# Experts stage: loops written out, router and masks of the next group formed among the expert matmuls, expert weights loaded in four pieces

**Profile.** How to read it: one execution, slowest core, us unless ns; L and a number is a source line. 1 busy time by engine, 2 the same in 40 slices (tenths; PEclk the granted TensorE clock), 3 DMA queues, 4 the chain that set the end, 5 groups by cost and what they waited for, 6 DMA issues and landing times. The chain is left out here.

```text
span 4890.7 us, 92857 instructions
## 1 busy us (share of the span) xinstructions
PE 4313.6 (88%) x33986; PEld 2679.3 (55%) x33986; DVE 2434.9 (50%) x6853; ACT 2702.5 (55%) x4720; POOL 2428.0 (50%) x2035
## 2 busy tenths in 40 slices
PE   7965798978599999999999999977999797999799
PEld 4532344643166666666666666654666454666455
DVE  2346453336344444444444444306898333888532
ACT  3443001217288888888888888834777212777411
POOL 0013000336099999989999999952222221222232
PEclk8888899989599999999999999979999899999899
DMA  1111212227402222222211222032110211111211
GB/s 61 51 56 48 69 40 66 69 77 272 46 8 26 26 29 28 24 24 24 24 24 24 24 24 24 2 115 89 39 37 27 64 52 53 36 40 33 71 52 48
DMA packets 293819, 237.73 MB, mean 49 GB/s; under 512 B 105720, under 2 KB 277528, under 8 KB 290072
## 3 DMA queue, kind: packets, MB, share of 16 engines
q1 hardware_dynamic: 293400, 232.22, 20.0%
HBM read 155.07 MB, written 76.68 MB: 47 GB/s over the span
## 5 line engine op out<-in xcount | busy, mean ns | idle before, releaser
L1834 POOL TENSOR_TENSOR mla_low<-mla_prob 128x896 bf16<-128x896 f32 (+2 forms) x1152 | 1700.2, 1505 | 214.4 <-ACT mla_prob L1940 191.8
L1940 ACT ACTIVATE mla_prob<-mla_scores 128x1024 f32<-128x1024 f32 (+2 forms) x1152 | 1095.0, 956 | 271.1 <-PE mla_scores L2011 214.0
L1851 DVE CUSTOM_DVE_ANT_0 mla_larger<-mla_mx,mla_above 128x512 f32<-128x512 f32 (+1 forms) x1152 | 718.4, 632 | 869.8 <-PE mla_mx L1974 785.9
L2033 PE MATMUL mla_op<-mla_vs,mla_prob 128*128 128x49 bf16 x7104 | 661.4, 187 | 46.6 <-DMA mla_kd<-kd_d 26.2
L1930 ACT ACTIVATE mla_above<-mla_md 128x512 f32<-128x512 f32 x1024 | 610.8, 597 | 152.9 <-PE mla_md L1964 64.3
L2011 PE MATMUL mla_scores<-mla_qs,mla_ks 99*128 99x512 bf16 (+3 forms) x2304 | 680.5, 370 | 6.0 <-ACT mla_prob L1940 6.0
L2035 PE MATMUL mla_op<-mla_vs,mla_low 128*128 128x49 bf16 x7104 | 650.8, 185 | 0.0
L2033 PEld LDWEIGHTS mla_op<-mla_vs,mla_prob 128*128 128x128 bf16 x7104 | 542.8, 98 | 155.5 <-DMA mla_kd<-kd_d 34.8
L2035 PEld LDWEIGHTS mla_op<-mla_vs,mla_low 128*128 128x128 bf16 x7104 | 473.8, 98 | 200.4 <-issue 6.9
L2362 POOL TENSOR_TENSOR win_rn<-win_ssm,win_half 128x16 f32<-128x16 f32 x64 | 186.4, 2913 | 677.5 <-DVE win_ssm L2388 677.5
L1974 PE MATMUL mla_mx<-mla_ks,mla_qs 96*128 96x512 bf16 (+1 forms) x1152 | 411.6, 376 | 61.9 <-DVE mla_mpart L1860 35.6
(11 more groups left out here) (282 smaller groups left out, 7114.0 us busy)
## 6 DMA issues: line engine op xcount, KB each, us to landing
mla_qs<-qk_d SPq DMA_DIRECT2D x96, 128.0 KB, 7.4
mla_ks<-qk_d SPq DMA_DIRECT2D x96, 128.0 KB, 7.2
win_tab<-in_tables SPq DMA_DIRECT2D x64, 128.0 KB, 2.2
mid_d<-win_y SPq DMA_DIRECT2D x64, 128.0 KB, 1.7
ff_h<-mid_d SPq DMA_DIRECT2D x32, 256.0 KB, 4.2
ff_x<-mid_d SPq DMA_DIRECT2D x16, 512.0 KB, 5.4
v_d<-latent_vpart SPq DMA_DIRECT2D x8, 784.0 KB, 5.0
mla_vs<-v_d SPq DMA_DIRECT2D x16, 392.0 KB, 11.8
```

Source lines behind the costliest of these rows:

```text
L1834: nc.gpsimd.tensor_tensor(low[:, n % RING, 0:w], x, high(x), ALU.subtract).then_inc(low_done, 1)
L1851: last = nc.vector.tensor_tensor_reduce(larger[:, at:at + w], mx[:, at:at + w], above[:, k % 2, at:at + w], 1.0, -3e38, ALU.add, ALU.max, ...
L1940: nc.scalar.activation(prob[:, n % RING, 0:width(n)], score_banks[n % 2][:, 0:width(n)], ACT.Exp, scale=float(HD1) ** -0.5).then_inc(p_don ...
L2033: nc.tensor.matmul(o, high(prob[:, n % RING, col + x:col + x + P]), vs[:, h % 2, k, :], start=n == first_of[c] and j == 0 and x == 0, stop ...
```

**Timings so far.**

| what | value |
|---|---|
| time, median of 3 runs | 4917.1 us (4913.69 to 4922.7) |
| the profiled execution: its time / its span | 4892.44 us / 4890.7 us |
| mean granted TensorE clock | 0.929 |
| PE busy in the span | 4313.6 us (88%) |
| DVE busy | 2434.9 us (50%) |
| ACT busy | 2702.5 us (55%) |
| L828, matmuls of the experts | 512 records, 233.3 us busy |
| L800, VectorE's adds of the experts | 256 records, 123.9 us busy |

**Reference program.**

```python
logits = jnp.einsum('bsh,eh->bse', hidden_states, router_w) + router_b
routing_weights = jax.nn.softmax(logits, axis=-1)
_, top_k_indices = jax.lax.top_k(routing_weights, TOP_K)      # TOP_K = 2
mask = jax.nn.one_hot(top_k_indices, E, dtype=hidden_states.dtype).sum(axis=-2)
out = jnp.einsum('bse,ehd,bsd->bsh', mask, expert_w, hidden_states)
out = out + jnp.einsum('bse,eh->bsh', mask, expert_b)
...
x = x + _L0_attn_ref(xn, ...) + _L0_ffn_ref(xn, ...)
```

**Patch.** Only `experts` is changed. The loops over groups are unrolled by Python, with the work of a group as small functions. For group g + 1, the router's matmuls are placed in the second tile of group g, the turning of the mask in its fourth tile and the products with the biases behind that tile; VectorE's ranking, masks and start of `acc` move accordingly, and `mask` gets a second buffer. The four products with the biases of a group stand together, and `acc` is started in two halves. The experts' weights come in four transfers, each issued when the one before has landed, and TensorE and VectorE wait at first for the router's weights and the biases only; the input of group g + 2 is issued when its buffers are free.

```diff
--- before.py
+++ after.py
...
+    BANKS = E0 // 2
...
-        mask = f.sb("mask", [P, SUB, E0])
+        mask = f.sb("mask", [P, 2, SUB, E0])
...
+        ep = f.psum("ep", [P, BANKS, 512])
+        router = f.sem("router")
...
+        turned_in = [f.sem(f"turned_in{u}") for u in range(2)]
...
+        def live(g):
+            return 0 <= g < NG
         @block.sync
         def _(sp):
+            def load(g):
+                if not live(g):
+                    return
+                u = g % 2
+                if g >= 2:
+                    sp.wait_ge(ep_done, BANKS * SUB * (g - 1))
+                sp.dma_start(xnT[:, u, :, :], xnTg[g]).then_inc(turned_in[u], 16)
+                if g >= 2:
+                    sp.wait_ge(start_done, 2 * (g - 2) + 2)
+                sp.dma_start(xin[:, u, :, :], xg[g]).then_inc(loaded[u], 16)
+            sp.dma_start(wr[:, :, :], rows(router_wT)).then_inc(router, 16)
+            sp.dma_start(br[:, :], spread(router_b)).then_inc(router, 16)
+            load(0)
+            sp.dma_start(be[:, :], expert_b).then_inc(router, 16)
+            wes = expert_wT.rearrange("(c p) e h -> p c e h", p=P)
+            for b in range(BANKS):
+                sp.dma_start(we[:, :, 2 * b:2 * b + 2, :], wes[:, :, 2 * b:2 * b + 2, :]).then_inc(weights, 16)
+                sp.wait_ge(weights, 16 * b + 16)
+            load(1)
+            for g in range(NG):
+                load(g + 2)
+                sp.wait_ge(acc_done, E0 * SUB * (g + 1))
+                sp.dma_start(rg[g], acc[:, g % 2, :, :]).then_inc(stored[g % 2], 16)
             for u in range(2):
...
+                sp.wait_ge(stored[u], 16 * (NG // 2))
...
         @block.gpsimd
         def _(pool):
...
         @block.vector
         def _(dve):
...
+            dve.wait_ge(router, 48)
+            def rank(g):
+                if not live(g):
+                    return
+                dve.wait_ge(rp_done, g + 1)
+                if g:
+                    dve.wait_ge(index_done, SUB * g)
+                nc.vector.tensor_tensor(logit[:, :, :], rp[:, 0:SUB * E0].rearrange("p (s e) -> p s e", s=SUB),
+                                        br[:, :].unsqueeze(1).broadcast_to([P, SUB, E0]), ALU.add).then_inc(logit_done, 1)
+                dve.wait_ge(logit_done, g + 1)
+                for s in range(SUB):
+                    nc.vector.max(best[:, s, :], logit[:, s, :]).then_inc(best_done, 1)
+                dve.wait_ge(best_done, SUB * g + SUB)
+                if g:
+                    dve.wait_ge(chosen_done, g)
+                for s in range(SUB):
+                    nc.vector.max_index(index[:, s, :], best[:, s, :], logit[:, s, :]).then_inc(index_done, 1)
+            def choose(g):
+                if not live(g):
+                    return
+                dve.wait_ge(index_done, SUB * g + SUB)
+                if g:
+                    dve.wait_ge(each_done, 2 * g)
+                nc.vector.tensor_copy(chosen[:, :, :], index[:, :, 0:2]).then_inc(chosen_done, 1)
+                dve.wait_ge(chosen_done, g + 1)
+                if g:
+                    dve.wait_ge(mask_done, g)
+                for k, m in enumerate((first, second)):
+                    nc.vector.tensor_tensor(m[:, :, :], order[:, :, :],
+                                            chosen[:, :, k:k + 1].broadcast_to([P, SUB, E0]), ALU.is_equal).then_inc(each_done, 1)
+                dve.wait_ge(each_done, 2 * g + 2)
+                if g >= 2:
+                    dve.wait_ge(acc_done, E0 * SUB * (g - 1))
+                    dve.wait_ge(mp_done, g - 1)
+                nc.vector.tensor_tensor(mask[:, g % 2, :, :], first[:, :, :], second[:, :, :], ALU.add).then_inc(mask_done, 1)
+            def begin(g):
+                if not live(g):
+                    return
+                dve.wait_ge(loaded[g % 2], 16 * (g // 2) + 16)
+                if g >= 2:
+                    dve.wait_ge(stored[g % 2], 16 * (g // 2))
+                for h in range(2):
+                    dve.wait_ge(bp_done, 2 * g + h + 1)
+                    nc.vector.tensor_tensor(acc[:, g % 2, 2 * h:2 * h + 2, :], bp[:, h, :].rearrange("p (s d) -> p s d", d=D),
+                                            xin[:, g % 2, 2 * h:2 * h + 2, :], ALU.add).then_inc(start_done, 1)
+            def accumulate(g, s):
+                if not live(g):
+                    return
+                t = SUB * g + s
+                dve.wait_ge(start_done, 2 * g + s // 2 + 1)
+                if s == 0:
...
+                for e in range(E0):
+                    if e % 2 == 0:
+                        dve.wait_ge(ep_done, BANKS * t + e // 2 + 1)
+                    else:
+                        dve.wait_ge(acc_done, E0 * t + e)
+                    if e and e % 2 == 0:
+                        dve.wait_ge(acc_done, E0 * t + e)
+                    nc.vector.scalar_tensor_tensor(acc[:, g % 2, s, :], ep[:, e // 2, D * (e % 2):D * (e % 2) + D],
+                                                   mask[:, g % 2, s, e:e + 1], acc[:, g % 2, s, :], ALU.mult, ALU.add).then_inc(acc_done, 1)
+            rank(0)
+            choose(0)
+            begin(0)
+            for g in range(NG):
+                accumulate(g, 0)
+                accumulate(g, 1)
+                rank(g + 1)
+                accumulate(g, 2)
+                choose(g + 1)
+                accumulate(g, 3)
+                begin(g + 1)
...
         @block.scalar
         def _(act):
...
+            for g in range(NG):
...
+                if g:
+                    act.wait_ge(bp_done, 2 * g)
...
         @block.tensor
         def _(pe):
...
+            pe.wait_ge(router, 48)
+            def route(g):
+                if not live(g):
+                    return
+                pe.wait_ge(turned_in[g % 2], 16 * (g // 2) + 16)
+                if g:
+                    pe.wait_ge(logit_done, g)
+                for s in range(SUB):
+                    for c in range(DC):
+                        last = nc.tensor.matmul(rp[:, E0 * s:E0 * s + E0], xnT[:, g % 2, c, P * s:P * s + P], wr[:, c, :],
+                                                start=c == 0, stop=c == DC - 1, skip_group_check=True)
+                last.then_inc(rp_done, 1)
+            def turn_mask(g):
+                if not live(g):
+                    return
+                pe.wait_ge(mask_done, g + 1)
+                if g:
+                    pe.wait_ge(maskT_done, g)
+                for s in range(SUB):
+                    last = nc.tensor.transpose(mp[0:E0, P * s:P * s + P], mask[:, g % 2, s, :], ident[:, :])
+                last.then_inc(mp_done, 1)
+            def add_biases(g):
+                if not live(g):
+                    return
+                pe.wait_ge(maskT_done, g + 1)
+                for h in range(2):
+                    if g:
+                        pe.wait_ge(start_done, 2 * (g - 1) + h + 1)
+                    for s in range(2):
+                        last = nc.tensor.matmul(bp[:, h, D * s:D * s + D], maskT[:, 2 * h + s, :], be[:, :],
+                                                start=True, stop=True, skip_group_check=True)
+                    last.then_inc(bp_done, 1)
+            def expert_pair(g, s, b):
+                t = SUB * g + s
+                if t == 0:
+                    pe.wait_ge(weights, 16 * b + 16)
+                else:
+                    pe.wait_ge(acc_done, E0 * (t - 1) + 2 * b + 2)
+                for c in range(DC):
+                    last = nc.tensor.matmul(ep[:, b, :], xnT[:, g % 2, c, P * s:P * s + P],
+                                            we[:, c, 2 * b:2 * b + 2, :].rearrange("p e h -> p (e h)"),
+                                            start=c == 0, stop=c == DC - 1)
+                last.then_inc(ep_done, 1)
+            route(0)
+            expert_pair(0, 0, 0)
+            expert_pair(0, 0, 1)
+            turn_mask(0)
+            expert_pair(0, 0, 2)
+            add_biases(0)
+            expert_pair(0, 0, 3)
+            for g in range(NG):
+                if g:
+                    for b in range(BANKS):
+                        expert_pair(g, 0, b)
+                for b in range(BANKS):
+                    expert_pair(g, 1, b)
+                    if b == 1:
+                        route(g + 1)
+                for b in range(BANKS):
+                    expert_pair(g, 2, b)
+                expert_pair(g, 3, 0)
+                expert_pair(g, 3, 1)
+                turn_mask(g + 1)
+                expert_pair(g, 3, 2)
+                expert_pair(g, 3, 3)
+                add_biases(g + 1)
```

More of the change, by code:

```diff
@@ L702, in experts @@
         bp = f.psum("bp", [P, 2, 512])
-        ep = f.psum("ep", [P, 4, 512])
+        ep = f.psum("ep", [P, BANKS, 512])
+        router = f.sem("router")
         weights = f.sem("weights")
         order_made = f.sem("order_made")
+        turned_in = [f.sem(f"turned_in{u}") for u in range(2)]
```

(18 more changed lines are left out.)

**Outcome.** New time over old: 0.9916, so faster.

The changed kernel took 4875.7 us (median of 4 runs, 4863.84 to 4884.72) against 4915.4 us (4 runs, 4907.52 to 4922.7): a ratio of 0.9916, 95% interval 0.9896 to 0.9936, so 39.7 us faster. The forecast was 4890 us, with 4880 to 4900.

A forecast was written before the change was run, and what follows sets the result against it. The prediction took TensorE to set the pace of the experts stage, the only one changed. It summed 17.5 us from seven groups and 9 from the start to 27 us off 4917: 4890 us, range 4880 to 4900.

The forecast's parts named there:

- TensorE sets the stage's pace and VectorE has room: Experts stage: in a 35.00 us stretch TensorE is busy 33.08 and VectorE 18.87; VectorE keeps more than 10 us of room.
- The waits for ScalarE's copy (0.68 us) and for VectorE's first adds (1.22 us): Between a group's first and second tile: 1.9 us go; with bias products 2.5 for each of seven groups, 17.5.
- the merging of the bias products: Each group's four bias products in one run instead of three save a fill or two more, about 0.5 us.
- The earlier start: Stage start: first matmul near 510 instead of 516.10, first tile ending near 524 instead of 528.25, pause gone; 9 us taken.
- The clock: Experts stage: granted clock of 1.00 in the full 35.00 us stretch used for pricing; no gain from the clock was counted.
- The sum: Experts stage: 17.5 us from seven groups plus 9 from the start, so 27 us off 4917, giving 4890.

**Why the prediction was too small.**

The main cause of the gain: TensorE no longer pauses behind each group's first tile, which saves the pauses, and also keeps its clock from falling behind them (to 0.50 for 3.4 or 6.8 us at a time in the traces with pauses). With the old order put back in the changed kernel, the time was that of before (ratio 0.9993) and the stage took 312.3 us instead of 271.4. With the old order kept, loops written out, and only its pauses filled with matmuls that nobody reads, the stage took 299.7 us instead of 314.5. The fill leaves the pauses' length in place (from the mask's turning to the second tile 3.85 us with it, 570.21 to 574.06, and 3.63 without, 568.28 to 571.91), so about 14 us of their cost in these two profiles was clock. The timed runs agree: the ratio to before went from 0.9993 (0.9970 to 1.0017) to 0.9946 (0.9923 to 0.9968) with the fill.

The forecast, point by point:

- TensorE sets the stage's pace and VectorE has room: right. After, TensorE is busy 249.44 of 250.00 us, and VectorE waits for it (92.8 us in all).
- The waits for ScalarE's copy (0.68 us) and for VectorE's first adds (1.22 us) leave TensorE's path, 2.5 us a group with the merged products: right, and a little small. Between undisturbed groups, from one turning of the mask to the next, the period went from 34.6 us (528.25 to 562.89) to 31.8 (710.01 to 741.82), 2.8 us. Of this the merging of the bias products gives the 0.5 that it was put at: the three runs of a group of before take 1.13, 0.69 and 0.69 us (L839 at 775.30, L842 at 784.71 and 792.40), 2.51 together, and the one run of after takes 1.99.
- The earlier start, put at 9 us: 5.4, so this term was too large. From the stage's first instruction to the second tile it took 28.4 us before (503.50 to 531.89) and 23.0 after. TensorE's first matmul comes 5.1 us earlier, but from there to the second tile it took 15.8 us before and still 15.5 after, where the forecast had the pause behind the first tile gone. The weights in pieces alone are worth 3.9 us of stage: with one transfer of 2 MB the stage took 275.3 us. In timed runs this is not to be seen (4873.5 against 4875.7 us).
- The clock, where the step failed. The forecast took the pauses' price to be their length, on a stretch with a granted clock of 1.00; what the clock loses behind a pause was put at nothing. Through the 250.00 us in which the changed kernel keeps TensorE busy for 249.44, the clock stays at 1.00; behind the pauses it falls to 0.50. Seven waits of 0.68 us, 4.8 us of idle time, made by turning the mask at the end of the group, cost 17.1 us; filled with extra matmuls, 5.2. The profile of before held the sign: its stretches of 565 to 600 and 670 to 705 us have a mean granted clock of 0.95, and the 35.1 us that the forecast took for a group contain these two falls; an undisturbed group takes 34.6.
- The sum, 17.5 + 9 = 27 us: the profiled stages give 30.4. Of these, 5.4 are the start, 19.7 seven undisturbed group periods, 1.9 what follows the last group's first tile, and 3.4 the two falls in the profile of before. Without the falls that makes 27.0, the forecast's own sum, but by luck: a start put 3.6 us too high made up for groups put 2.2 us too low and an end put at nothing.
- What is left is the step from 30.4 us to the timed gain of 39.7 (interval 31.5 to 51.1). The profiled execution of before (4892.44 us) lies near the lowest of 29 timed runs of that kernel (4890.06; median 4914.3). Loops written out alone, the same order at the same timed ratio, showed 6 falls and a stage of 314.5 us, 43.1 above the changed kernel's; the order put back showed 8 falls and 40.9. Both agree with 39.7. So one execution with unusually few falls was taken for the rule. That the timed runs of before had as many falls in this stage is inferred, not shown: they have no traces. Their granted clock, a mean over the whole program, fits: 24 of the 29 runs lie below the 0.929 of the profiled execution, and with filled pauses it was 0.930 to 0.934, against 0.921 to 0.928 for before beside them.

The turning of the mask that ends the period of before, and the one that begins the period of after:

```profile
562.89 0.60 PE L835 MATMUL moe_mp<-keep_ident,moe_mask 128*8 128x128 f32 x4
```

```profile
710.01 0.60 PE L880 MATMUL moe_mp<-keep_ident,moe_mask 128*8 128x128 f32 x4
```

The 43.1 us can be told apart in steps of single profiles (rounded): 14.9 from 314.5 to 299.7 (pauses filled, nearly all of it clock), 24.4 to 275.3 (order, 3.05 for each of 8 groups with the fill), 3.9 to 271.4 (pieces). Written-out loops bring nothing by themselves (ratio 0.9993).

What stays open: what decides whether a pause is followed by a fall (2, 6 and 8 of 8 groups with the pauses in the old order, 6 of 7 waits of 0.68 us), and why the timed ratio of the old order with filled pauses is as low as 0.9946, some 27 us, where its stage shows 15; its interval reaches to 0.9968, 16 us, and the latent attention alone, untouched, varied from 2018.2 to 2041.9 us between the profiles.

**What to carry to other kernels.**

A short pause of TensorE in a dense stage may cost several times its length (here 2.4 us for each 0.68): look at the granted clock of the few microseconds behind the pause, not at the mean of the stage, and price the pause with the slower matmuls that follow (here 10.03 us for 16 expert matmuls that take 7.13 at a clock of 1.00). Work that depends on another engine's answer is best issued with enough independent matmuls between question and answer, as the changed kernel does; where none can be moved there, matmuls that nobody reads can fill the gap and still win, as they did here (288.5 to 276.6 us). And before the stages of one profiled execution are taken as typical, its time should be set beside the timed median.

**What the runs showed of the hardware.**

That idle stretches of 0.68 us, one in each group of about 32 us, can be followed by 3.4 or 6.8 us at half clock (0.50, behind 6 of 7 of them) was not expected. The bias products with 8 rows, which stand next to those pauses, don't bring the clock down by themselves: where the mask was turned at the end of the group and the wait behind it filled, they follow the fill as before, and the clock stays at 1.00 for 240 us. The traces with filled pauses agree: 6 falls behind 7 pauses of 0.68 us and none once they were filled, 6 in the old order with the loops written out and none once its pauses were filled. Where TensorE was kept busy, the clock stayed up, 1.00 through 250 us of the changed kernel.
